# Group-norm statistics of a non-local block from sums of y and squares on ScalarE; first x sums in pairs

### Which function is being tuned?

```python
t = einsum('oc,bchw->bohw', Wt, x)      # x is (16, 1024, 32, 32), Wt, Wp, Wg are (512, 1024)
p = einsum('oc,bchw->bohw', Wp, x)
g = einsum('oc,bchw->bohw', Wg, x)
# per image, over all c*h*w: att[o] = sum(alpha[o] * p**o * g), o = 0..2
# y = sum over o of att[o] * alpha[o] * t**o
z = einsum('oc,bchw->bohw', Wz, y)      # Wz is (1024, 512)
mu  = mean(z, axis=(1, 2, 3))           # one number per image
var = mean((z - mu) ** 2, axis=(1, 2, 3))
out = (z - mu) * rsqrt(var + EPS) * gn_w + gn_b + x
```

### What was edited?

For image 0 VectorE forms the first x sums of a pair of blocks before the sums of the weights of that pair, instead of block by block. The mean of z is no longer taken by batch-norm statistics of z: `u_to_w` accumulates sums of y, which `mean_sum` weights by column sums of Wz (`column_sums`, once, from two more loads of Wz). The variance comes from squares of (z - mean), which ScalarE takes with an accumulator (`squares`), sixteen per image. The matmul of the mean moves into `t_group(b + 1, 0)`, that of the squares from after k = 4 to after k = 5 of `t_group(b, 1)`. VectorE scales as soon as the scale is there, and ScalarE waits for the shift. In the last image, rows 4 to 7 of image 14 are scaled and finished one per stage instead of in one block, rows 0 to 3 of z of the last image lie in a buffer of their own (`z_last`), and EPS is folded into the squares' sum.

```diff
-            def stat_means(b, bank):
+            def stat_mean(b, bank):
 
                 pe.wait_ge(ones_ready, 1)
+                pe.wait_ge(z1_copied, SET * b + 1)
                 pe.wait_ge(st_lo_ready, 2 * b + 1)
...
-            def t_group(b, h, use, stat_bank=None):
+            def t_group(b, h, use, squares_bank=None, mean_bank=None):
...
-                    if stat_bank is not None and k == 2:
-                        stat_means(b - 1, stat_bank)
-                    if stat_bank is not None and k == 4:
-                        stat_squares(b - 1, stat_bank)
+                    if squares_bank is not None and k == 5:
+                        stat_squares(b - 1, squares_bank)
+                    if mean_bank is not None and k == 2:
+                        stat_mean(b - 1, mean_bank)
...
                         elif k == 0 and j == 1:
                             pe.wait_ge(z1_copied, SET * b + i + 1)
+                            if i == 0:
+                                pe.wait_ge(st_step, ST_STEPS * b + 1)
...
+                    if last and j == 2 and k == 0:
+                        stat_mean(b, banks[odd][0])
...
-                    t_group(b + 1, 0, banks[1 - odd])
+                    t_group(b + 1, 0, banks[1 - odd], None, banks[odd][0])
...
                         act.wait_ge(fin_scaled, MZ * (b - 1) + i + 1)
...
 
+            def squares(b, j, tiles=range(SET)):
+
+                half = 0 if j in (2, 5) else 1
+                for i in tiles:
+                    m = i if j in (2, 6) else SET + i
+                    act.wait_ge(z_read, z_read_at(b, j) + i + 1)
+                    if j == 2 and i == 0:
+                        act.wait_ge(st_step, ST_STEPS * b + 1)
+                        if not (isinstance(b, int) and b == 0):
+                            act.wait_ge(var_summed, b)
+                    done = SQUARES * b + SET * (2, 4, 5, 6).index(j) + i
+                    if not (isinstance(done, int) and done == 0):
+                        act.wait_ge(z_squared, done)
+                    nc.scalar.activation(squared[:, :], z_row(b, m)[:, half * HALF:(half + 1) * HALF], ACT.Square,
+                                         bias=st[:, 1:2],
+                                         accum_out=square_part[:, 8 * half + m:8 * half + m + 1]).then_inc(z_squared, 1)
...
                     act.wait_ge(fin_scaled, MZ * b + n + 1)
+                    act.wait_ge(ab_ready, b + 1)
                     nc.scalar.activation(row, row, ACT.Identity,
                                          bias=shift_b[:, m:m + 1]).then_inc(fin_done, 1)
...
+                if not first:
+                    squares(b - 1, 6)
                 split_x(b, 1, 2)
...
-                    finish(b - 1, 4, MZ)
...
+                    if last:
+                        finish(b - 1, j + 1, j + 2)
+                    if j in (5, 6):
+                        squares(b, 2, (2 * j - 10, 2 * j - 9))
                 if not last:
                     y_split(b + 1, 0, 1 - odd)
+                squares(b, 4)
+                squares(b, 5)
...
+            squares(LAST, 6)
...
-                            for k in range(KB):
-                                dve.wait_ge(b12_early if k < 2 else b_landed[R12], 16)
-                                dve.wait_ge(b_lo_ready, k + 1)
-                                first_b_sum(R11, R12, R11, k)
-                                dve.wait_ge(b22_early if k < 2 else b_landed[R22], 16)
-                                dve.wait_ge(b_summed, 2 * k + 1)
-                                first_b_sum(RT, R22, R11, k)
-                                dve.wait_ge(a22_early if k < 2 else a22_landed, 16)
-                                dve.wait_ge(a21_early if k < 2 else a21_landed, 16)
-                                a_sum(s1_raw, a21_raw, a22_raw, k, ALU.add, s1_summed)
-                                dve.wait_ge(s1_summed, k + 1)
-                                a_sum(s2_raw, s1_raw, a11_raw, k, ALU.subtract)
-                                b_split(b, 1, k)
-                                a_split(s2_raw, 1, (k,))
+                            for c, b12, b22, a22, a21 in (
+                                    (0, b12_early, b22_early, a22_early, a21_early),
+                                    (2, b_landed[R12], b_landed[R22], a22_landed, a21_landed)):
+                                dve.wait_ge(b12, 16)
+                                for k in (c, c + 1):
+                                    dve.wait_ge(b_lo_ready, k + 1)
+                                    first_b_sum(R11, R12, R11, k)
+                                dve.wait_ge(b22, 16)
+                                for k in (c, c + 1):
+                                    dve.wait_ge(b_summed, 2 * c + k - c + 1)
+                                    first_b_sum(RT, R22, R11, k)
+                                dve.wait_ge(a22, 16)
+                                dve.wait_ge(a21, 16)
+                                for k in (c, c + 1):
+                                    a_sum(s1_raw, a21_raw, a22_raw, k, ALU.add, s1_summed)
+                                    dve.wait_ge(s1_summed, k + 1)
+                                    a_sum(s2_raw, s1_raw, a11_raw, k, ALU.subtract)
+                                    b_split(b, 1, k)
+                                    a_split(s2_raw, 1, (k,))
                             for k in range(KB):
                                 a_sum(s3_raw, a11_raw, a21_raw, k, ALU.subtract)
                         elif j == 1:
...
                 for i in range(SET):
                     dve.wait_ge(u_ready, SET * (2 * b + h) + i + 1)
                     w = ((Y12, Y22)[i // 2] if h else (Y11, Y21)[i // 2][odd])[:, i % 2, :]
-                    nc.vector.tensor_tensor(w, banks[(odd, 1 - odd)[h]][i][:, :], w, ALU.mult).then_inc(w_ready, 1)
+                    nc.vector.scalar_tensor_tensor(out=w, in0=banks[(odd, 1 - odd)[h]][i][:, :], scalar=1.0, in1=w,
+                                                   op0=ALU.mult, op1=ALU.mult,
+                                                   accum_out=y_sum_part[:, KY * h + i:KY * h + i + 1]).then_inc(w_ready, 1)
...
-            def deviations(b, at):
+            def mean_sum(b):
+
+                dve.wait_ge(w_ready, SET * (2 * b + 2))
+                if isinstance(b, int) and b == 0:
+                    dve.wait_ge(colsum_ready, 1)
+                else:
+                    dve.wait_ge(st_summed, 2 * b)
+                nc.vector.scalar_tensor_tensor(out=y_weighted[:, :], in0=y_sum_part[:, :], scalar=1.0,
+                                               in1=wz_colsum[:, :], op0=ALU.mult, op1=ALU.mult,
+                                               accum_out=st[:, 0:1]).then_inc(mean_step, 1)
+                dve.wait_ge(mean_step, 2 * b + 1)
+                nc.vector.tensor_scalar(st[:, 2:3], wz_total[:, :], coef[:, b, 0:1], st[:, 0:1],
+                                        ALU.mult, ALU.add).then_inc(mean_step, 1)
+                dve.wait_ge(mean_step, 2 * b + 2)
+                split_stat(b, 0, st[:, 2:3])
+
+            def mean_done(b, at):
 
                 dve.wait_ge(st_summed, 2 * b + 1)
-                nc.vector.tensor_scalar(st[:, 1:2], banks[at][0][:, 0:1], banks[at][0][:, 1:2], -1.0 / P,
+                if not (isinstance(b, int) and b == 0):
+                    dve.wait_ge(ab_ready, b)
+                nc.vector.tensor_scalar(st[:, 1:2], banks[at][0][:, 0:1], banks[at][0][:, 1:2], -1.0 / COUNT,
                                         ALU.add, ALU.mult).then_inc(st_step, 1)
-                dve.wait_ge(st_step, ST_STEPS * b + 1)
-                nc.vector.tensor_scalar(st[:, 2:3], mean_var[:, 0:1], st[:, 1:2], None, ALU.add).then_inc(st_step, 1)
-                dve.wait_ge(st_step, ST_STEPS * b + 2)
-                nc.vector.tensor_scalar(st[:, 3:4], st[:, 2:3], st[:, 2:3], mean_var[:, 1:2],
-                                        ALU.mult, ALU.add).then_inc(st_step, 1)
-                dve.wait_ge(st_step, ST_STEPS * b + 3)
+
+            def square_sum(b):
+
+                dve.wait_ge(z_squared, SQUARES * b + SQUARES)
+                nc.vector.tensor_reduce(st[:, 3:4], square_part[:, :], AX.X, ALU.add).then_inc(var_summed, 1)
+                dve.wait_ge(var_summed, b + 1)
                 split_stat(b, 1, st[:, 3:4])
 
             def variance(b, at):
 
                 dve.wait_ge(st_summed, 2 * b + 2)
-                nc.vector.tensor_scalar(st[:, 4:5], banks[at][0][:, 2:3], banks[at][0][:, 3:4], 1.0 / P,
+                nc.vector.tensor_scalar(st[:, 5:6], banks[at][0][:, 2:3], banks[at][0][:, 3:4], 1.0 / COUNT,
                                         ALU.add, ALU.mult).then_inc(st_step, 1)
-                dve.wait_ge(st_step, ST_STEPS * b + 4)
-                nc.vector.tensor_scalar(st[:, 5:6], st[:, 4:5], EPS, None, ALU.add).then_inc(st_step, 1)
+
+            def column_sums():
+
```

(94 more changed lines are left out.)

### What did one profiled run look like?

How to read it: one execution, slowest core, us unless ns; L and a number is a source line. 1 busy time by engine, 2 the same in 40 slices (tenths; PEclk the granted TensorE clock), 3 DMA queues, 4 the chain that set the end, 5 groups by cost and what they waited for, 6 DMA issues and landing times. The chain is left out here.

```text
span 2587.3 us, 34410 instructions
## 1 busy us (share of the span) xinstructions
PE 2545.1 (98%) x11170; PEld 2094.0 (81%) x11170; DVE 1936.3 (75%) x2896; ACT 876.3 (34%) x1295; POOL 625.5 (24%) x447
## 2 busy tenths in 40 slices
PE   8999999999999999999999999999999999999995
PEld 6888888888888888888888888888888888888884
DVE  8876677777667777666867778877887777877787
ACT  4322222222222222222424433344334433344333
POOL 2442234333223333223102210222102221122201
PEclk9999999999999999999999999999999999999997
DMA  3211211111211111111425533454335544355334
GB/s 133 79 49 66 66 49 65 49 49 49 65 63 51 51 47 48 65 65 49 147 74 187 179 131 123 153 195 159 134 118 174 189 144 136 128 182 182 134 139 163
DMA packets 111340, 279.81 MB, mean 108 GB/s; under 512 B 7840, under 2 KB 7840, under 8 KB 111264
## 3 DMA queue, kind: packets, MB, share of 16 engines
q1 hardware_dynamic: 93984, 216.04, 25.3%
q10 hardware_dynamic: 17280, 62.92, 6.0%
HBM read 211.82 MB, written 67.11 MB: 108 GB/s over the span
## 5 line engine op out<-in xcount | busy, mean ns | idle before, releaser
L810 DVE TENSOR_TENSOR split_b<-flat_t,split_b 128x512 fp32r<-128x512 f32 x448 | 407.4, 917 | 331.7 <-ACT split_b L556 331.7
L1243 POOL TENSOR_TENSOR flat_t<-flat_t 128x512 f32<-128x512 f32 x248 | 404.2, 1651 | 780.4 <-DVE split_b L810 742.9
L556 ACT CAST split_b<-flat_t 128x512 fp32r<-128x512 f32 x448 | 279.1, 623 | 867.8 <-PE bank_b L368 428.1
L366 PE MATMUL bank_a<-split_b,split_a 128*128 128x512 f32 x768 | 301.0, 392 | 8.0 <-DVE split_b L810 7.3
L366 PE MATMUL bank_b<-split_b,split_a 128*128 128x512 f32 x768 | 300.4, 391 | 3.8 <-DVE split_a L797 3.2
L367 PE MATMUL bank_a<-split_b,split_a 128*128 128x512 f32 x768 | 299.7, 390 | 0.0
L368 PE MATMUL bank_a<-split_b,split_a 128*128 128x512 f32 x768 | 299.5, 390 | 0.0
L367 PE MATMUL bank_b<-split_b,split_a 128*128 128x512 f32 x768 | 298.9, 389 | 0.0
L368 PE MATMUL bank_b<-split_b,split_a 128*128 128x512 f32 x768 | 298.8, 389 | 0.0
L1271 POOL TENSOR_TENSOR y_raw<-y_raw 128x512 f32<-128x512 f32 x120 | 191.7, 1627 | 321.7 <-DVE y_raw L945 245.4
L633 ACT CAST x_hi<-x_raw 128x1024 fp32r<-128x1024 f32 x128 | 135.0, 1055 | 335.6 <-PE bank_a L368 179.4
(11 more groups left out here) (127 smaller groups left out, 4924.5 us busy)
## 6 DMA issues: line engine op xcount, KB each, us to landing
x_raw<-in_x_dram SPq DMA_DIRECT2D x132, 512.0 KB, 4.0
flat_t<-in_x_dram SPq DMA_DIRECT2D x61, 1024.0 KB, 5.0
fin<-in_x_dram SPq DMA_DIRECT2D x120, 512.0 KB, 5.1
out_dram<-fin ACTq DMA_DIRECT2D x116, 512.0 KB, 4.2
flat_t<-in_x_dram SPq DMA_DIRECT2D x4, 512.0 KB, 9.1
flat_t<-in_wpg_t_dram SPq DMA_DIRECT2D x4, 512.0 KB, 9.9
z_sb<-in_wt_t_dram SPq DMA_DIRECT2D x4, 512.0 KB, 5.1
z_sb<-in_wz_t_dram SPq DMA_DIRECT2D x4, 512.0 KB, 6.7
```

The source lines that it names most:

```text
L366: nc.tensor.matmul(bank, hi_w, hi_x, start=first, stop=False, skip_group_check=resumed)
L556: nc.scalar.copy(b_hi[:, k, :], flat_t[:, 4 * B_FROM[j] + k, :]).then_inc(b_hi_ready, 1)
L810: nc.vector.tensor_tensor(b_lo[:, k, :], flat_t[:, 4 * B_FROM[j] + k, :], b_hi[:, k, :].bitcast(FP32), ALU.subtract).then_inc(b_lo_ready, 1)
L1243: nc.gpsimd.tensor_tensor(d, i0, i1, op).then_inc(b_summed, 1)
```

### How fast was the old version?

| | before |
|---|---|
| time, median of 3 runs | 2588.25 us (2587.09 to 2589.66) |
| profiled execution: its time, its span | 2589.54 us, 2587.3 us |
| TensorE clock granted, mean | 0.995 |
| PE busy | 2545.1 us (98%), 11170 matmuls |
| VectorE (DVE) busy | 1936.3 us (75%) |
| ScalarE (ACT) busy | 876.3 us (34%) |
| GpSimd (POOL) busy | 625.5 us (24%) |
| PE idle, first 60 us / 60 to 2540 us / last 48 us | 11.7 / 5.2 / 26.0 us |

### What happened to the run time?

The edit cost 1.4% of the run time.

The changed kernel takes 2624.92 us (median of 4 runs, 2624.18 to 2626.25) against 2587.8 us for the kernel before in the same set (4 runs). The ratio is 1.0143, with a 95% interval of 1.0125 to 1.016: slower, by 37 us. The forecast was 2606 us with a range of 2594 to 2613 us, so the direction was right and the size was half of what came. The profiled executions differ by 34.7 us (spans 2587.3 and 2622.0 us).

A forecast was written before the change was run, and what follows sets the result against it. TensorE was taken to bound the kernel, busy 2545.1 of 2587.3 us. Terms: 2588.25 + 17.5 (steady images) - 1.4 (start) + 2 (last image) = 2606 us, range 2594 to 2613.

The forecast's parts named there:

- The chain in the steady images: Steady images: squares' matmul 2.7 us later delays first scaled row, finished rows and bank reading by net 1.85 us.
- The steady images as a whole: Images with the late matmul: TensorE idle about 1.25 us in each of 14, 17.5 us more.
- The slack of 0.6 us: Steady images: VectorE ends reading the t bank at 1946.6, TensorE reuses it at 1947.20.
- What the shorter chain gives back: Steady images: one VectorE step less saves 0.2 us, scaling without waiting for the shift about 0.65 us.
- The start: Image 0: paired first sums fill a VectorE wait; the fourth release of TensorE keeps the gain, 1.4 us less.
- The release that was to come 1.4 us earlier: Image 0: second release of TensorE, at 23.11 us in the kernel before, comes 1.4 us earlier.
- The last image: Last image: spread rows move idle time, sixteen squares queue, statistics chain ends about 2 us shorter; net 2 us more.
- The way to the other side: Whole kernel: late matmul hidden, only 1.4 us of start and some 3 us of last image count, 2584 us; faster 0.10.

### Why was the prediction right in direction and short by half?

The forecast was 2606 us (2594 to 2613), slower; measured were 2624.92 us, slower. The main cause of the loss is the place of one tiny matmul. The matmul that sums the squares over partitions was moved from after chunk 4 to after chunk 5 of the t product, a chunk being twelve matmuls or 2.72 us. Put back after chunk 4, with all the rest of the change kept, the kernel takes 2592.42 us instead of 2624.92; the kernel before with only this move takes 2629.71 us instead of 2588.18.

**The chain in the steady images: right in kind.** The prediction said that the matmul, 2.7 us later, pushes the variance, four finished rows and ScalarE's reading of the t bank past TensorE's reuse of the bank. The trace shows it: first finished row 3.27 us after the matmul, bank read by ScalarE after 10.5 to 11.2 us, and fourteen stops of TensorE for VectorE's reading of that bank. None of them is there with the matmul back after chunk 4.

**The steady images as a whole: mis-sized.** This is the first step that failed. The term of 14 x 1.25 = 17.5 us measured 26.2 us, 1.87 us per image. In two neighbouring images of the middle the start of TensorE's next matmul is late by 1.06 and 1.76 us, 1.41 us in the mean (the profile lists shorter waits, 18.1 us in all fourteen, since it counts from the modelled end of the matmul before). The second matmul after a stop starts 0.34 us after the first instead of 0.23, which adds 0.11 us. And a second wait appeared, at chunk 6 of the t product that follows, where TensorE's weight load now waits for a split of x:

```profile
2061.29 0.19 PEld L390 LDWEIGHTS bank_a<-x_hi,w_hi 128*128 128x128 f32 x1 [0.50 <-DVE x_lo L999]
```

Two starts of matmuls lie 0.45 us apart there, then 0.34, which is 0.34 us per image more. The late read of the bank delays VectorE's splits behind it: the same waits on the split of x are there when the kernel before gets only the late matmul. Together 1.41 + 0.11 + 0.34 = 1.86 us. The prediction counted only the first stop and nothing behind it.

That its first stop came near is partly luck, as two errors in it pull in opposite directions. The slack of 0.6 us was read in one image of the kernel before; in the next one VectorE's first of four reads of the bank ends at 2028.2 us and TensorE reuses the bank 1.0 us later:

```profile
2027.50 2.70 DVE L945 TENSOR_TENSOR y_raw<-bank_a,y_raw 128x512 f32<-128x512 f32 x4 [3.30 <-ACT y_raw L650]
...
2029.23 0.39 PE L366 MATMUL bank_a<-x_hi,w_hi 128*128 128x512 f32 x1
```

So the slack is 0.8 us in the mean. The other error is the next step.

**What the shorter chain gives back: about half.** The prediction took 0.85 us off for one VectorE step less and for scaling ahead of the shift. VectorE did start to scale 1.8 us after the matmul instead of 2.7, and the first finished row started 0.75 us sooner. But at TensorE's stop less was left. With nothing but the late matmul in the kernel before, TensorE's next matmul is late by 1.94 us in the mean of the fourteen images, with the whole change by 1.46 us: 0.48 us are given back. (The two kernels differ by 0.76 us per image; the rest is a shorter second wait, and two stretches of seven matmuls at a granted clock of 0.50 that only the former had.) With the matmul back after chunk 4 the shorter chain brings nothing: in the middle images the first finished row starts 4.00 us after the matmul, against 4.01 to 4.07 us in the kernel before, because ScalarE's program has a split of x ahead of it, which ended only then. ScalarE also needs the shift, and GpSimd's last step for it (128x8) grew from 0.20 to 0.97 us while VectorE was scaling; here that cost only about 0.1 us, as the scaled row was ready at nearly the same time.

**The start: right in the sum, not in the place.** Pairing the first x sums was to bring 1.4 us. The third product of image 0 starts at 34.39 instead of 35.69 us, 1.3 us ahead, of which 0.2 us was there before the paired sums (the last matmul of the first product started at 18.35 instead of 18.55 us). The release that was to come 1.4 us earlier came 0.76 us earlier, and a wait of 0.74 us appeared ahead of it. The gain also varies: from that last matmul to the third product the two profiled kernels without the pairing took 17.1 and 17.0 us, the four with it 13.8 to 16.0 us.

**The last image: wrong in size.** This is the second step that failed. Forecast as 2 us more; measured 9.8 us. That spreading the late rows (4 to 7 of image 14) only moves TensorE's idle time was right in kind: ScalarE waits for each scaled row ahead of the next split of y into its high and low parts. But instead of one stop of 3.3 us there are three of about 4 us, and with each the granted clock falls. The terms that failed, 26.2 - 17.5 = 8.7 us and 9.8 - 2 = 7.8 us, make up nearly all that the forecast lacked. The changed kernel, 2572 to 2582 us, TensorE:

```profile
2573.68 0.80 PE L390 MATMUL bank_a<-y_hi,wz_split 128*128 128x512 f32 x1 [3.88 <-POOL y_lo L1377]
2574.28 0.63 PE L391 MATMUL bank_a<-y_lo,wz_split 128*128 128x512 f32 x1
2574.70 0.63 PE L392 MATMUL bank_a<-y_hi,wz_split 128*128 128x512 f32 x1
```

The last two start 0.42 us apart, against 0.23 us before the stop, and the granted clock is 0.50 there: the lower of the two levels, 1.2 against 2.4 GHz. The Trainium skill, "TensorE: Matmul & The Clock Gate", section "What's actually happening", gives an idle state at 1.2 GHz and a busy one at 2.4 GHz; the starts agree. The product z is computed in seven stages. The start of each in the last image, counted from the start of z stage 0 (2515.70 and 2540.60 us), shows where the time went:

| z stage, in the order of the last image | before | after | later by |
|---|---|---|---|
| stage 2 (waits 0.58 / 4.21 us) | 6.2 | 9.8 | 3.6 |
| stage 1 | 11.8 | 18.2 | 6.4 |
| stage 3 (waits 3.34 us / none) | 20.7 | 23.6 | 2.9 |
| stage 4 (none / 3.88 us) | 29.1 | 33.1 | 4.0 |
| stage 5 | 34.6 | 40.0 | 5.5 |
| stage 6 (none / 4.12 us) | 40.0 | 49.7 | 9.7 |
| matmul of the squares | 54.1 | 63.4 | 9.3 |
| end of the span | 71.6 | 81.4 | 9.8 |

The first of these stops belongs mostly to the late matmul again (ScalarE reads the t bank 3.6 us later relative to z stage 0, and 2.7 us of that are the moved matmul); with the matmul back after chunk 4 it shrinks from 4.2 to 1.5 us. The other two belong to the spread rows: they stay with the matmul back after chunk 4, and go when the rows are in one block again. The chain of waits of the changed kernel runs through them:

```profile
2567.72 1.21 DVE x_raw L1126
2568.95 1.16 ACT x_raw L742
2570.13 0.34 ACTq L747
2570.57 0.63 ACT y_hi L704
2571.34 2.31 POOL y_lo L1377
```

A scaled row, its finish, its store, only then the split that TensorE needs. With the matmul after chunk 4, putting these rows back in one block took 2582.18 us, and finishing each one stage later on ScalarE took 2582.24 us, both 10.2 us below the 2592.42 us of chunk 4 alone. The prediction also priced a square at about 0.79 us; in a row they take 0.91 us each (0.72 us, the read of the accumulator, and a gap), and the last fourteen run without a break behind the late finishes, from 2590.80 to 2603.4 us.

**The way to the other side** was to be 2584 us if the late matmul were hidden. It was not hidden; but with matmul and rows back in their places the rest of the change did reach 2582.18 us, 6 us under the kernel before. The squares on ScalarE and the mean from sums of y are no loss in the steady images: 82.01 us per image with the matmul after chunk 4, against 82.02. In the last image of the kernel with both put back TensorE waited 3.5 us for the statistics at the end, against 6.9 and then 1.3 us before. In the profiled executions, 9.5 us apart, 2.7 us were gained before the first steady image, 0.3 in the steady ones and 6.5 in the last image; in the kernel before twelve matmuls of the last image ran at the lower clock, 0.2 us more each. Which part of the change brings how much of this was not measured.

### What carries over to other kernels?

Where an engine's program has a block of work that waits for a late result ahead of the instruction that frees a buffer, the slack of that buffer is counted from the event that starts the wait; here a tiny matmul moved by one chunk cost 32.5 us, while 125 us of work taken off an engine that did not bound the kernel brought nothing in the steady images. Price a new stop of the bounding engine with what follows it: the restart, the next splits that are late too, and sometimes the clock. Read the slack in more than one image. When work is spread over stages, put the part that waits behind, not ahead of, what the next stage needs.

### What did the runs show of the hardware?

A small GpSimd operation took several times as long while VectorE scaled rows, with two tensors read from SBUF. The last step of the shift (128x8) took 0.20 us in all sixteen images of the kernel before, where VectorE waited for it, and 0.97 to 1.02 us in all sixteen of the changed one, where VectorE was scaling. In four of these images the step ahead of it was caught as well. The changed kernel, GpSimd, 2530 to 2623 us:

```profile
2536.71 1.40 POOL L1303 TENSOR_SCALAR shift_t<-gnw,st 128x8 f32<-128x8 f32 x1
2538.29 1.02 POOL L1307 TENSOR_TENSOR shift_b<-shift_t,gnb 128x8 f32<-128x8 f32 x1 [0.18 <-POOL shift_t L1303]
```

VectorE's first scaling started 0.06 us after the start of the first of these two. In the other twelve images it started 0.16 us after it, and this operation took 0.35 us, as in the kernel before. The Trainium skill, "GPSIMD Engine Reference", section "8. Key points", says that GpSimd shares its SBUF interfaces with VectorE and contends with its instructions of two SBUF inputs; the scaling has two, and the trace agrees. That the operations are so small and yet lose about 0.8 to 1 us was not expected.

A stop of the same length does not always cost clock, and a shorter one can. In the profiled execution of the kernel before, the stop of 3.34 us at 2536.43 us was followed by twelve matmuls at the lower level; in the profiled execution of the kernel with chunk 4 and the rows in a block, a stop of 3.34 us before the same stage left the granted clock at 1.00 over the whole stretch (columns behind the stretch: its length, then busy time of PE, PEld, VectorE, ScalarE, GpSimd, granted clock, DMA share, GB/s):

```profile
2518.00:2560.00 42.00, 33.66 (x147) 26.99 (x145) 31.96 (x55) 26.77 (x53) 7.64 (x6) 1.00 0.40 150
```

One execution shows both. In the kernel before with only the late matmul, a stop of 3.35 us at 2561.41 us left the granted clock at 1.00, and one of 3.34 us at 2575.94 us was followed by 0.50 for seven matmuls. In the same execution two of five stops of 2.05 us in the steady images were followed by 0.50, for seven matmuls each; behind the other three it stayed at 1.00. A clock that falls in one execution and not in another may be part of the spread between runs; that was not measured.
